# Hybrid attention, FFN and selective-scan block: B and C rows in sixteen transfers, the second pair's convolution on 64x64 quarters, gates copied first, step and step times input on GpSimd

### What does this kernel compute?

```
x, res = split(layernorm(h) @ W_in)                    # 512 channels each
x      = silu(depthwise_conv_same(x, K_conv) + b_conv)  # 4 taps
delta_r, B, C = split(layernorm(h) @ W_x, [64, 80])     # 64 | 16 | 16 columns
delta  = softplus(delta_r @ W_dt + b_dt)
for each of 16 states n:                                # a recurrence over time
    h_n[t] = exp(delta[t] * A_n) * h_n[t-1] + delta[t] * x[t] * B_n[t]
y      = sum_n h_n * C_n + x * D
out    = (y * silu(res)) @ W_out + b_out
```

### What does the change do?

The B rows now come in eight transfers of one row and the C rows in eight of two, in the order in which the steps use them. The convolution of the second pair multiplies 64x64 quarters of the taps in place of 128x128 diagonals, half of it after i=5 and half after i=7; for the last channel tile the columns of W_in and the taps are stored with their halves crossed. ScalarE copies the gate tiles out of PSUM one by one (after i=13, 15, 15, 17) and applies silu to them once, after i=19; TensorE makes them after the same i. The second pair's step (an addition) and step times input (a product) are on GpSimd after i=6 and i=8 and no longer on VectorE after i=6 and i=9. The product of i=7 goes from GpSimd to VectorE, the transposes are copied after decay 11 and not 12, and the first pair's gating comes after i=22 and not 20.

```diff
--- before.py
+++ after.py
...
 NB = NS // 2
-COPY_AT, STEP_PARTS_AT, CHANNELS_AT, TURNED_AT, GATES_AT = (1, 2), (3, 4), 7, 12, (15, 17)
-STEP_AT, STEP_TIMES_U_AT, GATED_AT = 6, 9, NS + 4
-STEPS_ON_PE, CONV_ON_PE, TURN_ON_PE, RES_ON_PE = 3, 5, 11, (13, 15)
+COPY_AT, STEP_PARTS_AT, CHANNELS_AT, TURNED_AT, RES_AT, GATES_AT = (1, 2), (3, 4), 7, 11, (13, 15, 15, 17), NS + 3
+STEP_AT, STEP_TIMES_U_AT, GATED_AT = 6, 8, NS + 6
+STEPS_ON_PE, CONV_ON_PE, TURN_ON_PE, RES_ON_PE = 3, (5, 7), 11, (13, 15, 15, 17)
 W_OUT_ON_PE, RESIDUAL_ON_PE = (NS + 7, NS + 9), (NS + 11, NS + 13)
 SKIP_AT = (8, NS + 8)
-POOL_CH = (7, 15, 23)
+POOL_CH = (15, 23)
...
         quarter = sb("quarter", [P, HQ])
+        kcross = sb("kcross", [P, CONV])
         bt = sb("bt", [P, TT, NB])
...
         zs = (early, sres[:, PD:DT, :])
-        taps = wqkv[:, :, :].rearrange("p c n -> p (c n)")[:, 0:PD * CONV * P].rearrange(
+        taps = wqkv[:, :, :].rearrange("p c n -> p (c n)")[:, 0:PD * CONV * HQ].rearrange(
             "p (d j n) -> p d j n", d=PD, j=CONV)
-        skips = wqkv[:, :, :].rearrange("p c n -> p (c n)")[:, PD * CONV * P:PD * CONV * P + DT * HQ].rearrange(
+        skips = wqkv[:, :, :].rearrange("p c n -> p (c n)")[:, PD * CONV * HQ:PD * CONV * HQ + DT * HQ].rearrange(
             "p (d n) -> p d n", d=DT)
...
-        loads = "x0 x1 cst wqkv rope vec parts w1 w2 rows win gates wx wdt wproj wout".split()
-        names = ["ld_" + n for n in loads] + [f"bload{i}" for i in range(3)] + [f"cload{i}" for i in range(4)] + """
+        loads = "x0 x1 cst wqkv rope vec parts w1 w2 rows win kcross gates wx wdt wproj wout".split()
+        names = ["ld_" + n for n in loads] + [f"{n}load{k}" for n in "bc" for k in range(NB)] + """
             setup_p setup_v setup_a norms sums below gamma link
...
             up1 hid1 hhi1 hlo1 down1 fout1 up2 hid2 hhi2 hlo2 down2 fout2
-            xdp xdev xin xcp tap conv taps convp dtp abs relu ez lz delta_first delta uu res sres du bstore
+            xdp xdev xin xcp tap conv taps convp dtp abs relu ez lz delta_first delta uu res rescp sres du bstore
             b_rows b_out quarter diag zeroed turn turned decay_first decay dbu0 dbu_g dbu_p scan ch_p ch_v yacc y wo woev store""".split()
...
-
-        def b_group(n):
-
-            return 0 if n == 0 else 1 if n <= 4 else 2
...
             w_in = t["w_in"].rearrange("(c p) n -> p c n", p=P)
-            load("win", win[:, :, 0:D_INNER], w_in[:, :, 0:D_INNER])
+            load("win", win[:, :, 0:D_INNER - P], w_in[:, :, 0:D_INNER - P])
+            o = VEC["kconv"][0] + (DT - 1) * CONV
+            for r in range(2):
+                frm, to = D_INNER - P + r * HQ, D_INNER - P + (1 - r) * HQ
+                load("win", win[:, :, to:to + HQ], w_in[:, :, frm:frm + HQ])
+                load("kcross", kcross[(1 - r) * HQ:(2 - r) * HQ, :], t["vec"][r * HQ:(r + 1) * HQ, o:o + CONV])
             load("wx", wx[:, :, :], t["w_x"].rearrange("(c p) n -> p c n", p=P))
...
-            spread_rows(bbc, slice(0, 1), b_even, "bload0")
-            spread_rows(bbc, slice(1, 3), b_even, "bload1")
-            spread_rows(cbc, slice(0, 4), c_rows, "cload0")
-            spread_rows(bbc, slice(3, NB), b_even, "bload2")
-            for i in range(1, 4):
-                spread_rows(cbc, slice(4 * i, 4 * i + 4), c_rows, f"cload{i}")
+            for k in range(NB):
+                spread_rows(bbc, slice(k, k + 1), b_even, f"bload{k}")
+                if k >= 2:
+                    spread_rows(cbc, slice(2 * (k - 2), 2 * (k - 1)), c_rows, f"cload{k - 2}")
+            for k in range(NB - 2, NB):
+                spread_rows(cbc, slice(2 * k, 2 * k + 2), c_rows, f"cload{k}")
             y3 = out.rearrange("(a p) n -> p a n", p=P)
...
             pool.wait_ge(s["ld_vec"], LD)
-            for d in range(PD):
-                for j in range(CONV):
-                    g.tensor_scalar(taps[:, d, j, :], ident, kconv[:, PD + d, j:j + 1], None, ALU.mult)
             g.tensor_tensor(quarter[:, :], ident[:, 0:HQ], ident[:, HQ:P], ALU.add).then_inc(s["quarter"], 1)
             pool.wait_ge(s["quarter"], 1)
+            pool.wait_ge(s["ld_kcross"], 2 * LD)
+            for d in range(PD):
+                weights = kconv[:, PD, :] if d == 0 else kcross[:, :]
+                for j in range(CONV):
+                    g.tensor_scalar(taps[:, d, j, :], quarter[:, :], weights[:, j:j + 1], None, ALU.mult)
             for d in range(DT):
...
                 pool.wait_ge(s["du"], PD * (i // NS + 1))
-                pool.wait_ge(s[f"bload{b_group(n)}"], LD)
+                pool.wait_ge(s[f"bload{n // 2}"], LD)
                 if i >= 2 * RING:
...
+            def step_second():
+
+                pool.wait_ge(s["lz"], 2)
+                pool.wait_ge(s["relu"], DT)
+                g.tensor_tensor(delta[:, PD:DT, :], delta[:, PD:DT, :], zs[1], ALU.add).then_inc(s["delta"], 1)
+
+            def step_times_u_second():
+                pool.wait_ge(s["delta"], 2)
+                pool.wait_ge(s["uu"], DT)
+                g.tensor_tensor(du[:, PD:DT, :], delta[:, PD:DT, :], u[:, PD:DT, :], ALU.mult).then_inc(s["du"], PD)
+
             def product(i):
-                pool.wait_ge(s[f"cload{i % NS // 4}"], LD)
+                pool.wait_ge(s[f"cload{i % NS // 2}"], LD)
                 if i >= TC_RING:
...
                 product(i)
+                if i == STEP_AT:
+                    step_second()
+                if i == STEP_TIMES_U_AT:
+                    step_times_u_second()
                 if i + 2 * RING <= LAST:
...
-            def gate(d):
+            def copy_res(d):
                 act.wait_ge(s["res"], d + 1)
...
                     act.wait_ge(s["delta"], 2)
-                a.activation(sres[:, d, :], ps[:, RES_BANK[d], :], ACT.Silu).then_inc(s["sres"], 1)
+                a.activation(sres[:, d, :], ps[:, RES_BANK[d], :], ACT.Copy).then_inc(s["rescp"], 1)
+
+            def gate(q):
+                act.wait_ge(s["rescp"], (q + 1) * PD)
+                pair = sres[:, q * PD:(q + 1) * PD, :]
+                a.activation(pair, pair, ACT.Silu).then_inc(s["sres"], 1)
...
                     du_turned(1)
-                if i in GATES_AT:
-                    for d in range(GATES_AT.index(i) * PD, (GATES_AT.index(i) + 1) * PD):
-                        gate(d)
+                for d in range(DT):
+                    if i == RES_AT[d]:
+                        copy_res(d)
+                if i == GATES_AT:
+                    for q in range(PAIRS):
+                        gate(q)
                     a.preload_act_table_set(EXP_LN)
...
-            def step(q):
-
-                e = 1 - q
-                pair = slice(q * PD + e, (q + 1) * PD)
-                dve.wait_ge(s["lz"], q + 1)
-                dve.wait_ge(s["relu"], (q + 1) * PD)
-                v.tensor_tensor(delta[:, pair, :], delta[:, pair, :], zs[q][:, e:PD, :], ALU.add).then_inc(s["delta"], 1)
+            def step():
+
+                dve.wait_ge(s["lz"], 1)
+                dve.wait_ge(s["relu"], PD)
+                v.tensor_tensor(delta[:, 1, :], delta[:, 1, :], zs[0][:, 1, :], ALU.add).then_inc(s["delta"], 1)
...
                 conv(d)
-            step(0)
+            step()
...
             def product(i):
-                dve.wait_ge(s[f"cload{i % NS // 4}"], LD)
+                dve.wait_ge(s[f"cload{i % NS // 2}"], LD)
                 if i >= TC_RING:
...
             def gated(q):
-                dve.wait_ge(s["sres"], (q + 1) * PD)
+                dve.wait_ge(s["sres"], q + 1)
                 for d in range(q * PD, (q + 1) * PD):
...
                     scan(i)
-                if i == STEP_AT:
-                    step(1)
-                if i == STEP_TIMES_U_AT:
-                    for d in range(PD, DT):
-                        step_times_u(d)
                 if i == GATED_AT:
...
             ln_transposes(2, 16)
-            pe.wait_ge(s["ld_win"], LD)
+            pe.wait_ge(s["ld_win"], 3 * LD)
             pe.wait_ge(s["ld_wx"], LD)
...
-            def conv_pe(d):
-
-                pe.wait_ge(s["xcp"], d - PD + 1)
-                for i, j in enumerate((PAD, *OTHER_TAPS)):
+            def conv_pe(taps_):
+
+                for j in taps_:
                     to, frm = tap_columns(j)
-                    ins = mm(ps[:, CONV_BANK[d - PD], to], taps[:, d - PD, j, :], xs(d, frm), start=(i == 0),
-                             stop=(i == CONV - 1), skip_group_check=True)
-                ins.then_inc(s["convp"], 1)
+                    for d in range(PD, DT):
+                        for r in range(2):
+                            rows_, half = slice(r * HQ, (r + 1) * HQ), (r + d) % 2 * HQ
+                            ins = mm(ps[half:half + HQ, CONV_BANK[d - PD], to], taps[rows_, d - PD, j, :], u[rows_, d, frm],
+                                     start=(j == PAD), stop=(j == OTHER_TAPS[-1]), skip_group_check=True)
```

(21 more changed lines are left out.)

### What does the profiler show before the change?

The page is one execution under the profiler, slowest core; times in us unless marked ns, Lnnn a source line. Parts: engine busy times, 40 slices in busy tenths (PEclk is TensorE's granted clock), DMA queues, the critical chain, the costliest instruction groups (busy, mean ns, idle before and its releaser), DMA issues.

```text
span 245.5 us, 3459 instructions; the slowest of 8 cores (236.3 to 245.5 us)
## 1 busy us (share of the span) xinstructions
PE 215.0 (88%) x1300; PEld 125.1 (51%) x1300; DVE 183.8 (75%) x249; ACT 154.6 (63%) x235; POOL 114.6 (47%) x70
## 2 busy tenths in 40 slices
PE   8596789999999999986879984999975999989992
PEld 7452243211287687445444741654643576638772
DVE  4239796969866555598959999866899879977443
ACT  3266487999726953699599954848643524404890
POOL 3049337700003003039299995869577894330300
PEclk9799799999999999997999999599997699999999
DMA  6999400000000000589991000000000000000003
GB/s 134 301 321 290 105 15 0 3 0 1 3 0 4 0 0 3 90 205 167 223 304 51 0 4 0 0 0 0 4 0 0 0 3 0 3 0 0 0 3 85
DMA packets 8690, 14.24 MB, mean 58 GB/s; under 512 B 2944, under 2 KB 5760, under 8 KB 8160
## 3 DMA queue, kind: packets, MB, share of 16 engines
q1 hardware_dynamic: 8672, 14.00, 22.5%
HBM read 13.41 MB, written 0.59 MB: 57 GB/s over the span
## 4 chain that ended last, share of the span: by engine, by line
PE 51%; DVE 21%; DMA 12%; issue 7%; ACT 3%; POOL 3%; SPq 1%; DVEq 0%; POOLq 0%
DMA arena<-bc_rows 8%; PE ps L1232 6%; PE ps L1059 5%; DVE ps L932 5%; DVE arena L923 5%; PE ps L1208 5%; PE ps L1348 5%; PE ps L1370 4%; DMA wqkv<-in_w_qkv 3%; PE ps L1114 3%; PE ps L1079 3%; PE ps L1086 3%; PE ps L1313 3%; PE ps L1028 3%; PE ps L1400 2%
## 5 line engine op out<-in xcount | busy, mean ns | idle before, releaser
L434 POOL TENSOR_TENSOR arena<-arena 128x1024 f32<-128x1024 f32 x16 | 38.7, 2418 | 18.4 <-DVE arena L923 18.4
L427 POOL TENSOR_TENSOR arena<-qk,arena 128x1024 f32<-128x1024 f32 x15 | 36.6, 2442 | 10.1 <-DMA arena<-bc_rows 4.8
L600 ACT ACTIVATE ps<-h_lo,vec 128x511 f32<-128x511 f32 x32 | 20.8, 683 | 27.3 <-DVE arena L923 27.2
L932 DVE TENSOR_TENSOR_SCAN ps<-arena,ps 128x512 f32<-128x512 f32 x26 | 30.4, 1209 | 8.1 <-PE ps L1348 5.9
L923 DVE TENSOR_TENSOR_SCAN arena<-ps,arena 128x1024 f32<-128x1024 f32 x15 | 34.2, 2280 | 0.6 <-ACT ps L600 0.6
L543 ACT ACTIVATE arena<-ps 128x1536 f32<-128x1536 f32 (+1 forms) x22 | 30.3, 1416 | 3.7 <-PE ps L1208 3.1
L1370 PE MATMUL ps<-arena,quarter 64*64 64x512 f32 x192 | 25.5, 630 | 1.5 <-POOL arena L434 1.4
L1348 PE MATMUL ps<-arena,xa 128*128 128x128 f32 x128 | 19.2, 313 | 8.7 <-DVE qk L941 4.6
L366 POOL TENSOR_TENSOR xb<-xb,rows 128x1024 f32<-128x1024 f32 x2 | 4.7, 2350 | 45.7 <-ACT xb L461 30.4
L1348 PEld LDWEIGHTS ps<-arena,xa 128*128 128x128 f32 x128 | 18.0, 223 | 12.8 <-issue 8.6
L1348 PE MATMUL ps<-arena,xn 128*128 128x128 f32 x128 | 17.5, 295 | 5.1 <-DVE arena L941 3.4
(11 more groups left out here) (163 smaller groups left out, 401.2 us busy)
## 6 DMA issues: line engine op xcount, KB each, us to landing
arena<-bc_rows SPq DMA_DIRECT2D x4, 1024.0 KB, 24.4
arena<-bc_rows SPq DMA_DIRECT2D x1, 1280.0 KB, 20.5
h_hi<-in_w1t SPq DMA_DIRECT2D x1, 1024.0 KB, 12.1
h_lo<-in_w2t SPq DMA_DIRECT2D x1, 1024.0 KB, 15.0
wqkv<-in_w_qkv SPq DMA_DIRECT2D x1, 768.0 KB, 7.8
xa<-in_x SPq DMA_DIRECT2D x2, 256.0 KB, 2.8
arena<-in_rope SPq DMA_DIRECT2D x1, 512.0 KB, 8.6
parts<-in_parts SPq DMA_DIRECT2D x1, 512.0 KB, 9.5
```

The costliest lines, as they stand in the source:

```text
L427: g.tensor_tensor(*du_times_b(i), ALU.mult).then_inc(s["dbu_g"], 1)
L434: g.tensor_tensor(*state_times_c(i), ALU.mult).then_inc(s["ch_p"], 1)
L600: ins = a.activation(decay_in(i)[:, e, 1:SEQ], delta[:, d, 1:SEQ], ACT.Exp, scale=aneg[:, d, n:n + 1])
L932: v.tensor_tensor_scan(state_of(i)[:, e, :], decay_in(i)[:, e, :], inputs_in(i)[:, e, :], 0.0, ALU.mult, ALU.add).then_inc(s["scan"], 1)
```

### How fast was the old version?

| | us |
|---|---|
| time, median of 3 runs | 249.66 (247.69 to 252.47) |
| the profiled execution, its own time | 247.29 |
| its span on the slowest core (core 3) | 245.5 |
| first scan starts / last product with C ends | 110.9 / 217.2 |
| VectorE: scan of an even i / two half scans of an odd i / two half products | 2.28 / 2.31 / 1.27 |
| VectorE, start of scan 11 to start of scan 13 | 150.78 to 156.38 |
| TensorE: input of an odd i / y of two i, at full clock | 1.95 to 2.02 / 1.95 |
| ScalarE: one table load / both decays of a pair / copy of one gate tile's size | 1.28 / 1.30 / 0.60 |

### Faster or slower?

Change in run time: +1.4%.

| | before | after |
|---|---|---|
| median of 21 executions, us | 257.04 (246.35 to 262.27) | 260.14 (250.22 to 264.89) |
| ratio, 95% interval | | 1.0144 (1.0096 to 1.0193) |
| the profiled execution, us | 247.29 | 250.22 |
| span of the slowest core, us | 245.5 (core 3) | 248.4 (core 5) |

Some executions of either kernel, and all of the kernel of experiment 6, ran about 10 us longer at a lower clock on some cores; the medians in this table contain them, the ratios and the experiments' times leave them out. The change made the kernel 1.4% slower, about 3.6 us.

The account below looks back on a forecast made before the run. VectorE was taken to set the pace of the 32 steps, 5.6 us for two. Terms -2 +2.4 -1.5 +0.5 +0.5 +1.4 = +1.3 us were rounded to no change: 250.0 us, range 245.0 to 255.0.

Parts of the forecast that it names:

- VectorE sets the pace, and what counts is which input or decay comes late: In the 32 steps VectorE needs 5.6 us for two; time is lost where second-pair preparation makes inputs or decays late.
- VectorE's addition leaves and the faster convolution frees scan 7, which comes 2.5 us earlier: Scan 7: without VectorE's 2.12 us addition and with a cheaper convolution it starts at 133.9 us, 2.5 earlier.
- The half behind i=7 delays scan 8, so that scan 9 is 2 us late: Convolution's second half ends near 137, so scan 8 starts near 141 us, not 138.7, and scan 9 is 2 us late.
- slow case: TensorE's half clock at inputs 7 and 11 delays decays 8 and 12 by 3 us each: 256 us; over 2% slower, 0.16.
- Without the two products scan 11 is early, from 2 us late to 2 us early: Scans 9 to 11: with VectorE's two products (4.32 us) removed, scan 11 comes 2 us early, -2 in the sum.
- The transposes wait for GpSimd's product, 1 us, and cost some 3 more at half clock; 2.4 in the sum: Ahead of decay 12: transposes wait 1 us, some 3 more if TensorE's input takes 3.75 us, not 2; +2.4 us.
- The gates cost 0.5 us in steps 15 and 16: Steps 15 and 16: each gate copy stands ahead of the next decay and costs 0.5 us, +0.5 in the sum.
- The 1.5 us saved in steps 13 and 14: Steps 13 and 14: spreading the gates' 3.63 us saves about 1.5 us, -1.5 in the sum.
- the silu's 0.5: After step 19: the gates' silu with two table loads, about 5 us, costs 0.5 us.
- the gating's 1.4: After step 22: the first pair's gating costs 1.4 us that its earlier place partly hid.
- +1.3 us, rounded to no change: Whole kernel: the terms, mostly estimates, sum to +1.3 us, taken as no change; within 2% had chance 0.67.

Follow-up runs that it names:

- experiment 6: The kernel before with only its 128x128 convolution split over i=5 and i=7; time left open, scans 1 to 31 took 100.9 us on four cores, 98.5 before.

### Why the change made the kernel slower, and where the prediction went wrong

**Main cause of the measured outcome.** The second half of the second pair's convolution was put after i=7. There it stands on TensorE behind the input of step 7, which waits for VectorE's product of step 5, and behind the sums of steps 3 and 4. The silu of those channels waits for it, and the decay of step 8 stands behind the silu and a table load in ScalarE's list. Scan 8 then waited 3.5 to 5.1 us, and the stretch from scan 7 to scan 9 grew from 4.7 to 10.1 us, mean of eight cores; 0.9 of that is the product of step 7, which is now on VectorE. With the second half put back after i=5 and nothing else changed, that stretch took 6.5 to 6.6 us on every core and the kernel went from 1.0144 (1.0096 to 1.0193) to 0.9933 (0.9863 to 1.0003) of the kernel before. So without this placement the rest of the change does not make the kernel slower; its cheaper convolution (3.8 for 7.07 us of TensorE) is a gain. With only the convolution of the kernel before split over the same two places, the wait for decay 8 appeared too, 4.7 us on a core whose input 7 ran at the full clock.

**Second cause.** The copy of the transposes was put ahead of decay 12, and TensorE makes the transposes behind input 11 at half clock (3.75 us) and sums: scan 12 waited 3.2 us. With the copy after decay 12 scans 11 to 17 took 22.3 us for 24.1; the kernel took 1.0058 of before, with an interval that overlaps that of the change. With both placements put back it took about 0.98, from two executions. No run takes the product of step 7, the sixteen transfers or the later gating back alone.

Point by point:

- *VectorE sets the pace, and what counts is which input or decay comes late*: right. The busy time of VectorE fell by 4.6 us while its even scans waited 16.5 us for decays, 0.6 before.
- *VectorE's addition leaves and the faster convolution frees scan 7, which comes 2.5 us earlier*: right. On the core whose rows were read, the stretch from scan 5 to 7 fell from 8.1 to 5.6 us, 2.12 of it the addition and 0.39 the wait of scan 7. The mean fell by 3.5, from 9.1, as that wait was up to 4.9 us on other cores.
- *The half behind i=7 delays scan 8, so that scan 9 is 2 us late*: right. From scan 5 to 9 the mean went from 13.8 to 15.8 us. The 9.2 us from scan 7 to 9 that the forecast's times give came true on four cores. On the other four TensorE fell to the half clock ahead of or within input 7 (its product for step 7), after 2.9 to 3.6 us of idle time, and the stretch took 10.8 to 11.8. The forecast had this in its slow case only, at 3 us; on average it cost 0.9 us (10.1 less 9.2). Computing the first half twice, to fill the idle time, won back 0.5.
- *Without the two products scan 11 is early, from 2 us late to 2 us early*: the stretch from scan 9 to 11 fell by 3.65 us, about the 4 forecast. But the gain was lent. With step and product back on VectorE the kernel took 1.0139 of before, no different from the change. From scan 5 to 17 it took 45.0 us for 45.4, and scan 13 came 30.4 us after scan 5, for 30.8 with the move: what VectorE saved went into the wait for decay 12.
- *The transposes wait for GpSimd's product, 1 us, and cost some 3 more at half clock; 2.4 in the sum*: this step failed, in the wait and in the size. The product was no limit: it ended 4.6 to 5.3 us before TensorE came to the transposes (at 151.96 and 157.20 us on core 5). They stood behind input 11 and the sums, and the stretch from scan 11 to 13 grew by 3.85 us. The half clock was the rule: after 5.3 us of idle time input 11 took 3.75 us on all eight cores. About half of the idle time came from the late scan 8: with the convolution whole after i=5 it was 2.65 us, but input 11 still took 3.1 to 3.6 us on seven cores, and 3.1 of the 3.85 us stayed.
- *The gates cost 0.5 us in steps 15 and 16*: this term failed too. It was 1.8. Two copies, each behind its own matmuls, stand ahead of decay 16, and scan 16 waited 4.5 us. The 1.5 us saved in steps 13 and 14 was 1.95, the silu's 0.5 was 0.25, the gating's 1.4 was 1.3.
- *+1.3 us, rounded to no change*: this was the last failing step. The sum had the right sign, yet the answer was given as 250.0 us. The two mis-sized terms are 2.75 us, about the whole distance from 1.3 to the 3.9 us that the stretches add up to; the others nearly cancel. The range missed as well: the median of 260.14 us lies outside 245 to 255, and most of that distance, but not the 1.4%, is that the kernel before took 257.04 in the same runs and not 249.66.

The granted clock in the stretches of input 7, of input 9 with the sums behind it, and of input 11, in the kernel after on core 5, then input 7 on core 6 (window and its length, busy time of PE, PEld, DVE, ACT and POOL with their instructions, PEclk, DMA share, GB/s):

```profile
132.66:136.40 3.74, 3.74 (x20) 3.52 (x21) 3.74 (x3) 2.96 (x6) 0.93 (x1) 0.50 0.00 0
140.80:144.70 3.90, 3.90 (x36) 2.38 (x32) 0.00 (x0) 3.75 (x5) 1.65 (x1) 1.00 0.00 0
150.08:153.80 3.72, 3.72 (x20) 3.50 (x20) 3.72 (x3) 0.80 (x3) 3.72 (x2) 0.50 0.02 4
```

```profile
132.17:134.10 1.93, 1.93 (x16) 1.83 (x16) 1.93 (x2) 1.91 (x6) 0.00 (x0) 1.00 0.05 21
```

0.50 is 1.2 GHz and 1.00 is 2.4 GHz; the same input takes 3.75 us at one and 2.02 at the other. After the same 3.6 us of idle time core 5 fell and core 6 did not. The Trainium skill, in the page TensorE: Matmul & The Clock Gate, section Part 1: The HAM clock gate, says that these are the only two levels and that an idle TensorE falls back to the lower one. The trace agrees: these stretches show 0.50 or 1.00 and nothing else, and the lower level came behind idle times.

### What carries over to other kernels?

When work for a later stage is moved in fixed instruction lists, follow each moved piece to its consumer's consumer: half of a convolution, placed two steps later, held up a silu, a table load and a decay, and cost 3.6 us of scans 5 to 9 (15.8 less 12.2), more than the 3.3 us of TensorE that the quarters save. A gain on the fullest engine is only real if what it waits for next is early; read the idle time of its groups, by releaser, before counting busy time. And add up delays in order of time, since one stall can add to the idle time ahead of the next piece, and such idle time came ahead of the lower clock here.

### What did the hardware show that was not expected?

VectorE's step with both operands in SBUF took 2.12 us in the kernel before, where it started while a GpSimd product had 1.0 us left to run, and 1.20 us with step and product back on VectorE, where it started first. There the GpSimd product that started 0.25 us behind it took 3.15 us and not 2.35. First the GpSimd product of the kernel before, which ended at 134.88, while the step had started at 133.85:

```profile
132.53 2.35 POOL L427 TENSOR_TENSOR arena<-qk,arena 128x1024 f32<-128x1024 f32 x1 [0.51 <-POOL arena L434]
```

Then both with the step back on VectorE:

```profile
134.42 1.20 DVE L993 TENSOR_TENSOR h_lo<-h_lo,hid 128x1024 f32<-128x1024 f32 x1
...
134.67 3.15 POOL L449 TENSOR_TENSOR arena<-arena 128x1024 f32<-128x1024 f32 x1 [2.97 <-DVE arena L944]
```

So the 6.4 us that the two operations took on VectorE were partly a wait: without it they are 1.20 and, for the two products, at most the 2.87 us of that run. The Trainium skill states in SBUF — State Buffer, section SBUF: two separate sides, that the two engines share one pair of ports as an exclusive lock, which a VectorE instruction with two SBUF inputs needs against a GpSimd one that reads SBUF, and that the one that comes second waits for the whole instruction of the first. The trace agrees: the later one ended 0.80 us late, about the 0.95 us for which the first still ran.
